# Layer 1's projection with four tiles' norms first, its parts tile by tile and values first; the router's logits in two groups

### What is the reference?

```python
x = x + gb * _L0_ffn_ref(h, ...)                 # end of layer 0
h = _layernorm(x) * (1 + ca) + sa                # first norm of layer 1
# inside _L1_attn_ref, on h: a second norm, then one projection
h = (x - mu) * rsqrt(var + 1e-05) * ln_gamma + ln_beta
fused = einsum('bsd,ed->bse', h, expand)
query, key_ = fused[..., :32], fused[..., 32:64]
linear, pre_gelu = fused[..., 64:576], fused[..., 576:]
geglu = linear * gelu(pre_gelu)                  # first half: local part, second half: value
# router of layer 1's experts
scores = softmax(flat @ gate_w.T)
topk_w, topk_idx = top_k(scores, 2)
```

### What was edited?

In `experts0`, the last step signals after every pair of tiles (`sums_done`), the preparation of layer 1's modulation moves three steps forward in VectorE's list, and the statistics of tiles 4 to 7 leave the block. In `project1` these statistics stand between the folds of tiles 0 to 3; the square root and reciprocal of the first norm are made for four tiles at a time; the split into high and low parts is made tile by tile; all tiles are turned through one pair of banks; and the lists of all three engines are ordered anew. In `experts1` the logits of tiles 0 to 3 come between the first gate product and the first up product.

```diff
@@ experts0 @@
+                            if b == NSB + 2 and t % 2 == 1:
+                                mm.then_inc(sums_done, 1)
...
-                pw.slope_parts(dve)
-
-                finish_modulation(dve, mod1.rearrange("p (a b d) -> p a b d", a=2, b=3), gneg, gsign, mod_step)
-                dve.wait_ge(comb_done, NSB)
+                    if b == NSB - 1:
+                        pw.slope_parts(dve)
+                        finish_modulation(dve, mod1.rearrange("p (a b d) -> p a b d", a=2, b=3), gneg, gsign, mod_step)
+
                 for q in range(NT // 2):
+                    dve.wait_ge(sums_done, q + 1)
                     dve.tensor_tensor(part[:, q], sum_ps[:, q], gate.unsqueeze(1).to_broadcast([P, 2, D]), ALU.mult).then_inc(gated, 1)
-                for q in range(NT // 2):
+                for q in range(2):
                     dve.wait_ge(added, q + 1)
@@ project1 @@
         def turn_bank(t, k):
-            return ps[4 + k] if t % 2 else ps[6 + k]
+            return ps[6 + k]
@@ VectorE @@
-                def low(c):
-                    dve.wait_ge(h_hi_done, c + 1)
-                    dve.tensor_tensor(h_lo[:, :, half(c)], hT[:, :, half(c)], h_hi[:, :, half(c)], ALU.subtract).then_inc(h_lo_done, 1)
+                def low(t):
+                    toks = slice(t * P, (t + 1) * P)
+                    dve.wait_ge(h_hi_done, t + 1)
+                    dve.tensor_tensor(h_lo[:, :, toks], hT[:, :, toks], h_hi[:, :, toks], ALU.subtract).then_inc(h_lo_done, 1)
...
                 normed(3)
-                shifted(4)
+                tile_stats(dve, norm_sems, norm2, x_res[:, 4, :], stats, mv, 4)
                 factors(1)
-                shifted(5)
                 fold(0)
+                low(0)
+                tile_stats(dve, norm_sems, norm2, x_res[:, 5, :], stats, mv, 5)
                 fold(1)
-                normed(4)
+                low(1)
+                tile_stats(dve, norm_sems, norm2, x_res[:, 6, :], stats, mv, 6)
                 fold(2)
+                low(2)
+                tile_stats(dve, norm_sems, norm2, x_res[:, 7, :], stats, mv, 7)
                 fold(3)
+                low(3)
+                for t in range(4, NT):
+                    shifted(t)
+                    if t == 5:
+                        spread(1)
+                        normed(4)
                 normed(5)
-                low(0)
+                normed(6)
                 factors(2)
-                shifted(6)
-                normed(6)
-                shifted(7)
+                qk_rest(0)
                 normed(7)
                 fold(4)
+                low(4)
                 factors(3)
                 fold(5)
-                qk_rest(0)
+                low(5)
                 fold(6)
+                low(6)
                 fold(7)
-                low(1)
+                low(7)
                 values(0)
...
                 linears(0)
+                values(1)
                 qk_rest(1)
-                values(1)
                 linears(1)
@@ ScalarE @@
-                act.activation(std2[:], mv[:, :, 1], ACT.Sqrt, bias=eps_col[:]).then_inc(std2_done, 1)
+                spread(0)
                 act.wait_ge(pw.rest_loaded, 48)
                 deviation(0)
+                scaled(0)
                 deviation(1)
-                scaled(0)
+                fold(0)
+                high(0)
                 scaled(1)
-                for t in range(4):
-                    fold(t)
-                high(0)
+                fold(1)
+                high(1)
+                fold(2)
+                high(2)
+                fold(3)
+                high(3)
+                spread(1)
                 deviation(2)
+                qk_high(0)
                 scaled(2)
+                fold(4)
+                high(4)
                 deviation(3)
-                fold(4)
                 fold(5)
+                high(5)
                 scaled(3)
-                qk_high(0)
                 fold(6)
+                high(6)
                 fold(7)
-                high(1)
+                high(7)
                 value_gates(0)
                 linear_gates(0)
+                value_gates(1)
                 qk_high(1)
-                value_gates(1)
                 linear_gates(1)
@@ TensorE @@
                 idle_products(pe, ps[0], ident, 4)
-                for t in range(4):
-                    turn(t)
-                    idle_products(pe, ps[0], ident, (0, 2, 0, 6)[t])
+                turn(0)
+                idle_products(pe, ps[0], ident, 4)
+                turn(1)
+                idle_products(pe, ps[0], ident, 4)
                 pe.wait_ge(pw.lo_done, 4)
-                pe.wait_ge(h_lo_done, 1)
+                turn(2)
+                values(0)
+                turn(3)
+                values(1)
+                values(2)
+                values(3)
                 qk(0, 0)
                 qk(1, 0)
                 turn(4)
+                pe.wait_ge(qk_copied, 2)
+                linear(0, 0)
                 turn(5)
-                values(0)
                 turn(6)
                 turn(7)
-                values(1)
+                pe.wait_ge(v_done, 2)
+                linear(0, 1)
                 pe.wait_ge(fold0_done, NT)
                 pe.wait_ge(fold1_done, NT)
-                values(2)
-                values(3)
-                pe.wait_ge(qk_copied, 2)
-                linear(0, 0)
-                pe.wait_ge(v_done, 2)
-                linear(0, 1)
-                pe.wait_ge(h_lo_done, 2)
+                for t in range(HT, NT):
+                    values(t)
                 pe.wait_ge(v_done, 4)
                 qk(0, 1)
                 qk(1, 1)
-                for t in range(HT, NT):
-                    values(t)
                 pe.wait_ge(qk_copied, 4)
                 linear(1, 0)
                 linear(1, 1)
@@ experts1, TensorE @@
                             product(bank(q, 0), b, 0, toks).then_inc(gate_ready, 1)
+                            if unit == 0:
+                                route(0)
                             wait_pos(pe, glu_done, unit - 1)
                             product(bank(q, 1), b, 1, toks).then_inc(lin_ready, 1)
                             if unit == 0:
-                                route()
+                                route(1)
```

More of the change, by code:

```diff
@@ L297, in opening, with __init__ @@
     return sems
+class StatSems:
+    def __init__(self, nc, tag):
+        self.stats, self.mv = nc.alloc_semaphore(tag + "stats"), nc.alloc_semaphore(tag + "mv")
 class NormSems:
@@ L973, in experts0 @@
         (onehot_done, number_done, own_done, wcol_done, up_ready, sil_done, glu_done, turned, turn_copied, hi_done, lo_done,
-         sel_ready, back_done, comb_done, gated, added, mod_step) = (
+         sel_ready, back_done, comb_done, gated, added, mod_step, sums_done) = (
             sem(n) for n in ("onehot_done", "number_done", "own_done", "wcol_done", "up_ready", "sil_done", "glu_done", "turned",
-                             "turn_copied", "hi_done", "lo_done", "sel_ready", "back_done", "comb_done", "gated", "added", "mod_step"))
+                             "turn_copied", "hi_done", "lo_done", "sel_ready", "back_done", "comb_done", "gated", "added", "mod_step", "sums_done"))
         x_loaded = [sem(f"x_loaded{i}") for i in range(4)]
@@ L1061, in _ @@
                                                skip_group_check=True)
-                        mm.then_inc(comb_done, 1)
+                            if b == NSB + 2 and t % 2 == 1:
+                                mm.then_inc(sums_done, 1)
+                        if b < NSB + 2:
+                            mm.then_inc(comb_done, 1)
             @block.scalar
@@ L1244, in project1 @@
             sem(n) for n in ("qk_ready", "qk_hi", "qk_copied", "v_ready", "v_gate", "v_done", "l_ready", "l_gate", "l_done"))
-        norm2, norm3 = norm_sems.norms, norm_sems.norms + 1
+        norm2 = norm_sems.norms
+        third = StatSems(nc, "p1_")
         def half(c):
@@ L1269, in shifted @@
                         dve.wait_ge(hm_done, t - 5)
+                    if t >= HT:
+                        dve.wait_ge(norm_sems.mv, norm2 * NT + t + 1)
                     dve.scalar_tensor_tensor(z[t % 6][:], x_res[:, t, :], mv[:, t, 0:1], scale, ALU.subtract, ALU.mult).then_inc(z_done, 1)
@@ L1275, in normed @@
                     dve.wait_ge(hm_done, t + 1)
-                    tile_stats(dve, norm_sems, norm3, hm[:, t, :], stats, mv2, t)
+                    tile_stats(dve, third, 0, hm[:, t, :], stats, mv2, t)
                 def factors(g):
@@ L1288, in fold, with spread @@
                                       ALU.mult, ALU.add).then_inc(fold1_done, 1)
-                def low(c):
-                    dve.wait_ge(h_hi_done, c + 1)
-                    dve.tensor_tensor(h_lo[:, :, half(c)], hT[:, :, half(c)], h_hi[:, :, half(c)], ALU.subtract).then_inc(h_lo_done, 1)
```

(42 more changed lines are left out.)

### What does the profiler show before the change?

One profiled execution on the slowest core, in us unless ns is written; L12 is line 12 of the kernel. 1 busy time (PEld: TensorE's weight loads), 2 busy tenths in 40 slices (PEclk: granted clock), 3 DMA queues, 4 the chain that ended last, 5 costly groups with the idle time before them and its releaser, 6 DMA issues. The chain is left out here.

```text
span 820.8 us, 15528 instructions
## 1 busy us (share of the span) xinstructions
PE 751.5 (92%) x5292; PEld 659.6 (80%) x5292; DVE 540.7 (66%) x1276; ACT 388.5 (47%) x844; POOL 387.1 (47%) x395
## 2 busy tenths in 40 slices
PE   5889999999999999999979888999388999999996
PEld 4679999999889999989979855666377888788885
DVE  3577777777777777777467657784873763755454
ACT  4465656666656666656643222422363443322221
POOL 1476767677777776776400003240200252356552
PEclk9899999999999999999999968999799998999999
DMA  8100000000000000000020093985000100133422
GB/s 316 63 19 11 11 10 0 10 10 10 10 10 10 10 4 6 10 1 1 1 84 27 21 270 136 296 265 182 1 1 27 40 1 20 59 122 103 123 90 77
DMA packets 25459, 50.58 MB, mean 62 GB/s; under 512 B 4665, under 2 KB 16057, under 8 KB 24770
## 3 DMA queue, kind: packets, MB, share of 16 engines
q1 hardware_dynamic: 22914, 41.54, 16.0%
q0 software_dynamic: 2496, 8.39, 3.3%
HBM read 47.79 MB, written 2.13 MB: 61 GB/s over the span
## 5 line engine op out<-in xcount | busy, mean ns | idle before, releaser
L484 PE MATMUL o_ps<-wv_t,ckv 128*128 128x128 f32 x1152 | 152.0, 277 | 4.8 <-DVE outT L540 4.8
L484 PEld LDWEIGHTS o_ps<-wv_t,ckv 128*128 128x128 f32 x1152 | 138.5, 192 | 10.9 <-issue 10.5
L628 POOL TENSOR_SCALAR wide<-wide,rinv 128x128 f32<-128x128 f32 (+7 forms) x128 | 95.5, 746 | 100.5 <-DVE rinv L525 100.3
L585 ACT ACTIVATE wide<-s_ps,nmax 128x128 f32<-128x128 f32 (+7 forms) x128 | 94.9, 741 | 49.7 <-DVE nmax L532 48.2
L532 DVE CUSTOM_DVE_ANT_0 s_ps<-s_ps,mask_w 128x128 f32<-128x128 f32 (+7 forms) x128 | 96.9, 757 | 12.3 <-PE s_ps L461 9.4
L609 POOL TENSOR_TENSOR ckvT<-tok_T 128x512 f32<-128x512 f32 x64 | 82.3, 1287 | 10.9 <-DVE tok_T L513 10.9
L474 PE MATMUL t_ps<-ident,wide 128*128 128x128 f32 x576 | 83.9, 273 | 1.7 <-POOL wide L628 1.5
L572 ACT ACTIVATE wv_t<-t_ps 128x512 f32<-128x512 f32 (+3 forms) x128 | 65.9, 515 | 40.3 <-PE t_ps L474 39.8
L619 POOL TENSOR_TENSOR qk_lo<-ckvT,qk_hi 128x512 fp32r<-128x512 f32 x64 | 81.9, 1282 | 6.2 <-ACT qk_hi L551 6.1
L474 PEld LDWEIGHTS t_ps<-ident,wide 128*128 128x128 f32 x576 | 69.2, 140 | 12.5 <-POOL wide L628 3.0
L461 PE MATMUL s_ps<-qk_hi 128*128 128x256 f32 (+2 forms) x192 | 76.2, 397 | 1.3 <-ACT wo L590 0.7
(11 more groups left out here) (335 smaller groups left out, 1889.4 us busy)
## 6 DMA issues: line engine op xcount, KB each, us to landing
e_up<-in_w_up SPq DMA_DIRECT2D x16, 768.0 KB, 5.3
e_dn<-in_w_dn SPq DMA_DIRECT2D x16, 384.0 KB, 6.5
wu<-in_w_up SPq DMA_DIRECT2D x14, 256.0 KB, 3.2
w_qk<-in_wq_split SPq DMA_DIRECT2D x16, 128.0 KB, 2.2
wo<-in_wo_p SPq DMA_DIRECT2D x1, 2048.0 KB, 13.3
wd<-in_w_dn SPq DMA_DIRECT2D x14, 128.0 KB, 2.9
outT<-in_L_wmod SPq DMA_DIRECT2D x3, 512.0 KB, 5.7
wide<-in_wmod_p SPq DMA_DIRECT2D x1, 1536.0 KB, 6.3
```

The costliest lines, as they stand in the source:

```text
L484: mm = pe.matmul(o_ps[:, 0:P], ckv[:, kb, :], probsT[tv % 2][:, kb, :], start=(kb == 0), stop=(kb == tv))
L585: act.activation(out, view, ACT.Exp, bias=nmax[:, i % 4:i % 4 + 1], scale=-1.0, accum_out=rowsum[:, i % 4:i % 4 + 1]).then_inc(exp_done, 1)
L628: pool.tensor_scalar(p, p, rinv[:, t1 % 4:t1 % 4 + 1], 1.0, ALU.mult, ALU.mult).then_inc(norm_done, 1)
```

### How long did it take before?

| what | value |
| --- | --- |
| time, median of 3 runs | 824.12 us (820.26 to 824.9) |
| the profiled execution's own time | 822.64 us |
| its span | 820.8 us |
| PE busy | 751.5 us (92%) |
| DVE busy | 540.7 us (66%) |
| ACT busy | 388.5 us (47%) |
| POOL busy | 387.1 us (47%) |
| mean granted TensorE clock | 0.969 of full |

### What was predicted before the run?

TensorE bounds the projection once it has work, before that VectorE's norms and GpSimd's adds. Waits lose 6.2 us, 3.8 with the hand-over; less 1.3 for logits, plus 0.7 for the clock: 3.2 slower, 827.0 us, range 821.5 to 831.5.

### What happened to the run time?

About level: a run takes 0.47% more time than it did.

The changed kernel took 825.85 us, median of 18 runs; the kernel before, run beside it 18 times, had a median of 823.61. The ratio, taken of the means, is 1.0047, 95% interval 1.0033 to 1.0062: 3.9 us slower (826.7 against 822.8), 2.7 to 5.1. The medians alone differ by 2.2 us. One execution of the kernel before that took 4129.67 us is left out of the means. So the kernel is slower by less than 0.5%, and the difference is not zero. The profiled execution took 825.72 us, its span is 823.9 us (820.8 before).

What follows compares the result with a forecast made beforehand.

Steps and rivals of the forecast that it cites:

- The hand-over from the experts of layer 0: Between layer 0's experts and projection: GpSimd's adds end the block, the next starts near 585.0 instead of 587.48; 2.4 us gained.
- The first value product: Start of the projection: tile by tile, the first value product comes 1.3 us sooner after the block's start.
- Waits inside: TensorE in the projection: waits of 8 us, less 1.3 and less 0.5 for what waited before; 6.2 us lost.
- the turn behind the queries and keys: Projection, turn(4): waits for a scaling that stands behind the copies of queries and keys; 1.5 us.
- turns 5 to 7: Projection: these turns follow one another through one pair of banks; some 2 us of waits.
- the second linear part: Projection, linear(0, 1): values 0 and 1 wait for gates behind high(7) and a table load; TensorE idle about 3.3 us.
- the linear part behind the keys: Projection, linear(1, 0): directly follows the keys and waits for their copies, 0.69 and 0.68 us; some 1.5 in all.
- the first linear part: Projection, linear(0, 0): waits for the copies of queries and keys, with no values left to hide them; no separate size.
- The clock after those waits: Projection: the waits may themselves bring TensorE's granted clock down; 0.7 us added.
- Split logits: Layer 1's experts: two groups may avoid the 0.50 clock costing about 2.7 us; half counted, 1.3 us gained.

### Why was the prediction right?

The forecast was 827.0 us in a range of 821.5 to 831.5, most likely within 0.5%, else slower. The kernel took 825.85 us and is 0.47% slower. The sign and the main cause were right; the sum of 3.2 us against 3.9 measured owes its closeness to errors that cancel. The four stages behind layer 0's last sums are 4.6 us longer together in the traces. The forecast's working is also loose by a little: the waits that it names add up to 8.3 us and not 8, and 3.2 us on 824.12 give 827.3.

The main cause: the new order inside the projection lets TensorE run dry in front of the second half. With the old projection put back (and the earlier modulation, the signals after every pair of tiles and the split logits kept) the kernel took 818.54 us, 0.29% faster than before, instead of 0.47% slower: the new projection costs 6.3 us of time, give or take 2.1. Its stage, from the first scaled tile to the first attention score, grew from 45.7 to 54.3 us in the traces, and TensorE's waits behind its first product there from 0.92 to 8.78. The longest, 3.78 us, is one for values 0 and 1 to leave their banks, whose gates stand on ScalarE behind the high parts of all eight tiles and a table load of 1.28 us. These high parts end 6.6 us later than the old kernel's, counted from the first scaled tile, and by the rows most of that is already there in VectorE's norms: tile 7's second norm has its statistics at 22.6 us, where it had them at 16.5.

Point by point, the forecast's term first:

- The hand-over from the experts of layer 0, 2.4 us gained: 1.45 in the trace. This step was mis-sized. The forecast let the new block begin 0.5 us after the end of GpSimd's adds, which is what had passed after VectorE's statistics (0.48). But GpSimd's last add ended 1.69 us before the new block in the old kernel and 1.67 in the new one, and also 1.67 in the run with the old projection and all eight statistics kept inside. That block began 5.99 us after the last sums, the changed kernel's 5.98. Only the earlier start of the adds counts: they start 0.63 us before the end of the last sums instead of 0.81 after it. The forecast's reason for that, the modulation out of the way, is half of it: before, VectorE had finished the modulation and waited 0.42 us for the sums' one signal.
- The first value product 1.3 us sooner, counted from the new block's start: the first product of all comes 2.58 us sooner (10.64 us after the first scaled tile instead of 13.22). If this is what the term meant, it was mis-sized the other way.
- Waits inside, about 8 us: 8.78 in all. This step carried the forecast, and it held. Part by part, the turn behind the queries and keys was put at 1.5 and took 1.17, turns 5 to 7 at 2 and took 2.10, the second linear part at 3.3 and took 3.78, the linear part behind the keys at 1.5 and took 1.40; the first linear part had no figure and took 0.33. For the turns the size was right and the reason mostly not: 0.60 of the 2.10 us is a wait for the one pair of banks, the other 1.50 for a scaling that stands on ScalarE behind the fold and high part of the tile before. Moving the gates of values 0 and 1 ahead took the 3.78 us wait away but made the wait for turn 6 1.35 us longer, as those gates and their table load then delay the same scaling; the stage was 2.1 us shorter, with no certain gain in time (ratio 1.0037, 1.0014 to 1.0059).
- The clock after those waits, 0.7 us: 2.4 in the trace, 5.21 us for twelve matmuls that took 2.80 before. With products of an identity matrix filling the wait the clock held through those matmuls in both executions traced, but fell in the filling in one of them, and the timed runs were no faster (ratios 1.0063 and 1.0064).
- Split logits, 1.3 us as a half chance of 2.7: the stage of layer 1's experts was 2.5 us shorter in the trace, and 2.6 with that part alone. The clock stayed at 1.00. But with that part alone the kernel's ratio was 0.9995 (0.9972 to 1.0017), so in timed runs at most 2.3 us of it can be there.

Two things stay open. The first is this last gap, between stages in a trace and the time of a run. Four edits took 2 us or more off a stage in a trace, and none lowered the ratio by that much; two of them (identity products in the wait, and queries and keys ahead of values again in the second half) came out higher than the changed kernel, inside the intervals. One trace is one execution, and executions differ: five of the six others traced had a clock of 0.83 to 0.86 between 420 and 430 us, long before anything that was changed, where before and after had no fall. That fall alone does not make an execution slow, as one that had it reached the last sums first of all, at 578.18 us. Whether a fall that is avoided in one place comes more often in another was not tested.

The second is which part of the new projection makes its second half late. The four statistics moved into it, the high and low parts tile by tile, the one pair of turn banks and the order of the lists were changed together, and apart from the gates and the place of the keys none was run alone. The rows show what stands in VectorE's and ScalarE's way, not what each part costs.

### What carries over to other kernels?

When a block's tiles are processed one at a time so that the first products can start sooner, follow the last tile too: here, counted from the first scaled tile, the first product came 2.6 us sooner and the last tile's high part ended 6.6 us later. Before moving work out of a block to shorten it, look at how long each engine stood idle in front of the next block; the one whose last work ends a fixed time before it in both traces is the one that sets it. Where an item on one engine frees a bank that another waits for, ask also what moving it forward delays: here the two gates took the longest wait away and lengthened the one before it by 1.35 us. A gain of 2 us in one stage's trace needs timed runs before it is believed.

### What did the runs show of the hardware?

- The clock fell in the kernel before while TensorE was busy all the time by the profile (4.00 of 4.00 us, clock 0.89, then 0.50, the lower level, for 5.7 us), with 32 logit matmuls of 8 columns in a row. Six matmuls of 512 columns between two groups of 16 left it at 1.00, in all seven traces of it.
- The gelu table load took 1.28 us and the first gate started 1.30 us after the load did. The Trainium skill, on the page "ScalarE: Activation LUTs", section "What ACT_TABLE_LOAD costs", has 1283 ns for the load and adds a drain of about 1380 ns to every switch; this trace agrees with the load and shows no such drain.
- The projection's block began 1.67 us after GpSimd's last add by the profile, also where VectorE had by then stood idle for 2.77 us. After VectorE's last instruction it began 0.47 to 0.48 us later in the three traces where VectorE was last, but there GpSimd's distance was the same as ever, so leaving VectorE takes that or less. The Trainium skill, on the page "Perfetto Trace Analysis", section "GPSIMD Engine Instruction", calls the reported spans of that engine unreliable; here the distance was the same, 1.67 to 1.69 us, in all eight traces, so it could be used as a mark even if its parts are not known.
